# A fused attention and mixture-of-experts kernel: 64 indirect scatters issued four per unit instead of back to back

## What was changed

Before every fourth scatter GpSimd waits for `gu_full`, the count of units whose gate and up TensorE has finished: 8 before the first batch, 23 before the sixteenth and last. The scatters themselves are the same, and so is their order.

```diff
@@ -1291,6 +1291,7 @@
         FIRST, REST = range(0, 6), range(6, 3 * KT)
+        SENDS = 4
 
         def shared(half):
@@ -1743,6 +1744,8 @@
                         for kk in range(TOPK):
                             for t in range(TT):
+                                if t % SENDS == 0:
+                                    pool.wait_ge(S["gu_full"], 2 * GROUPS + (kk * TT + t) // SENDS)
                                 pool.indirect_dma_start(
                                     out=slot_dram, out_offset=bass.IndirectOffsetOnAxis(ap=posi[:, kk, t:t + 1], axis=0),
                                     in_=payload[:, kk, t, :], in_offset=None).then_inc(slot_out, 16)
```

## The computation

```python
xn = layernorm(x)                       # x: [2, 2048, 512], float32
x = x + attention(xn) + ffn(xn)

def ffn(x):                             # 4096 tokens, H = 512, 8 experts
    probs = softmax(x @ w_gate)
    topk_w, topk_ids = top_k(probs, 2)
    topk_w = topk_w / sum(topk_w)
    routed = sum over the two experts of topk_w * (silu(x @ gate_e) * (x @ up_e)) @ down_e
    shared = (silu(x @ w_sh_gate) * (x @ w_sh_up)) @ w_sh_down      # width 1024
    return routed + shared
```

## The kernel as it stood

| what | value |
|---|---|
| time, median of 3 runs | 1453.25 us (1453.04 to 1454.41) |
| profiled execution, its own time | 1454.3 us |
| its span | 1452.6 us |
| busy: TensorE, VectorE, ScalarE, GpSimd | 1319.0, 745.8, 518.3, 441.0 us |
| the 64 scatters (L1746, GpSimd) | first starts at 619.6, last at 702.0; median 958 ns each, and 0.30 us between two |
| a scatter, from issue to landing | 3.2 to 8.6 us, median 4.2 |
| raw load of the first step with scatters, issued | 632.53 and 633.12 us |
| gate and up of the second unit of that step, end | about 634.3 us |
| the same in the next step | 674.10 and 674.72; 674.5 us |

### Profiler output for the unedited kernel

The page is one execution under the profiler, slowest core; times in us unless marked ns, Lnnn a source line. Parts: engine busy times, 40 slices in busy tenths (PEclk is TensorE's granted clock), DMA queues, the critical chain, the costliest instruction groups (busy, mean ns, idle before and its releaser), DMA issues. The chain is left out here.

```text
span 1452.6 us, 30112 instructions
## 1 busy us (share of the span) xinstructions
PE 1319.0 (91%) x10714; PEld 914.3 (63%) x10715; DVE 745.8 (51%) x1679; ACT 518.3 (36%) x1033; POOL 441.0 (30%) x391
## 2 busy tenths in 40 slices
PE   1599999999999986987999989999999979999998
PEld 1467776777667755756677645555555547777775
DVE  4478778787878766842333333333333322323323
ACT  3444444444444425321222234444444421111111
POOL 0333443344333420077200012222112222444433
PEclk9699999999999988999999999999999989999999
DMA  5214423342334235233222433333333332454333
GB/s 167 92 70 150 147 105 126 125 168 105 107 132 168 103 138 198 88 88 89 88 87 88 75 116 116 111 109 113 116 116 113 107 123 77 167 181 174 130 131 117
DMA packets 94525, 174.94 MB, mean 120 GB/s; under 512 B 21504, under 2 KB 27776, under 8 KB 94464
## 3 DMA queue, kind: packets, MB, share of 16 engines
q1 hardware_dynamic: 79008, 136.49, 27.3%
q0 software_dynamic: 13248, 36.78, 8.9%
q10 hardware_dynamic: 2208, 0.82, 0.3%
HBM read 117.28 MB, written 56.77 MB: 120 GB/s over the span
## 5 line engine op out<-in xcount | busy, mean ns | idle before, releaser
L1270 PE MATMUL gu<-xT,WG 128*128 128x256 f16 x3072 | 349.5, 274 | 22.6 <-DMA x1s<-x_dram 12.4
L1270 PEld LDWEIGHTS gu<-xT,WG 128*128 128x128 f16 x3072 | 302.6, 99 | 73.6 <-issue 24.6
L1281 PE MATMUL rgu<-WG,xh 128*128 x876 | 214.8, 382 | 5.4 <-issue 5.4
L1251 POOL DMA_INDIRECT xg<-xn_dram,idx x76 | 72.3, 951 | 408.1 <-DVE idx L1246 392.4
L1288 PE MATMUL yp<-WD,ah 128*128 128x512 f16 x512 | 155.9, 387 | 20.4 <-DVE al L1699 20.4
L1694 DVE SCALAR_TENSOR_TENSOR actv<-gu,up_inv,sg 128x512 f32<-128x512 f32 x64 | 48.0, 749 | 212.4 <-ACT sg L1531 212.2
L1281 PEld LDWEIGHTS rgu<-WG,xh 128*128 128x128 f16 x876 | 86.1, 98 | 95.8 <-issue 12.3
L1531 ACT ACTIVATE sg<-gu,gate_inv 128x512 f32<-128x512 f32 x64 | 43.7, 682 | 266.5 <-PE gu L1270 266.5
L655 PE MATMUL ring<-hh,qkvT 128*128 128x256 f16 x512 | 116.4, 276 | 6.0 <-DVE hl L973 6.0
L655 PE MATMUL ring<-hl,qkvT 128*128 128x256 f16 x512 | 116.3, 275 | 0.0
L1944 DVE TENSOR_TENSOR alr<-rat,ahr 128x256 f16<-128x256 f32 x72 | 30.5, 424 | 160.7 <-ACT ahr L1910 160.7
(11 more groups left out here) (240 smaller groups left out, 2245.2 us busy)
## 6 DMA issues: line engine op xcount, KB each, us to landing
y_dram<-ysb SPq DMA_DIRECT2D x72, 256.0 KB, 3.0
xl<-in_L_attn_x SPq DMA_DIRECT2D x16, 512.0 KB, 4.3
xn_dram<-xn SPq DMA_DIRECT2D x16, 512.0 KB, 6.2
wraw<-in_L_ffn_w_gate_up SPq DMA_DIRECT2D x16, 512.0 KB, 6.5
xT_dram<-x SPq DMA_DIRECT2D x16, 512.0 KB, 2.8
xr<-in_L_attn_x SPq DMA_DIRECT2D x16, 512.0 KB, 5.7
x_dram<-x SPq DMA_DIRECT2D x32, 256.0 KB, 2.1
xT<-xT_dram SPq DMA_DIRECT2D x16, 512.0 KB, 6.3
```

The lines of the kernel that those rows point to most:

```text
L1251: pool.indirect_dma_start(out=xg[:, par], out_offset=None, in_=xn_dram, in_offset=bass.IndirectOffsetOnAxis(ap=idx[:, par, 0:1], axis=0)). ...
L1270: ins = pe.matmul(gu[:, h, f * tokens:(f + 1) * tokens], w[:, kk, b, a0:a0 + P], x[:, kk, a], start=(kk == 0 and (a, b) == PASSES[0]), sto ...
L1281: ins = pe.matmul(gu[bank][:], x(kk, a), w[:, 0, kk, b, :], start=(i == 0), stop=(i == len(done) - 1))
```

## A guess before measuring

Bound by each step's expert weights' load: loads would lose 13 us, as before (12.9 of the scatters' 17.7), while the clock gives back most of 4.8, so 1449.0 us, range 1441 to 1462.

## Timing with the edit

The kernel needs nearly the same time, 0.47% more.

The changed kernel took 1460.23 us, the median of 11 runs (1455.98 to 1464.59), beside 1453.47 us for the kernel before (12 runs, 1450.74 to 1457.24): a ratio of 1.0047, 95% interval 1.0033 to 1.006, so 6.8 us slower. The forecast, 1449.0 us, was 4.5 us faster. The profiled execution of after took 1457.72 us, with a span of 1456.0 us and a mean granted clock of 0.973; before had 1452.6 us and 0.972.

A forecast was written before the change was run, and what follows sets the result against it.

The forecast's parts named there:

- What bounds the stage: While the scatters go out, each step's expert weights' load bounds the kernel, not GpSimd; ScalarE waits behind it, TensorE lacks slack.
- the cost of the scatters before the change: Delay over the first steps under scatters: 5.4, 9.65 and 2.7 us, sum 17.7, of which 12.9 are delay of loads.
- Which scatters do the harm: Those within the load's flight of 10.7 us: eight or nine before, four after, starting just after the load is issued.
- Proportion to the count: Each load's delay goes by its scatters' count: about half of 6.4, so 3.2 us in each of four steps, 13 in all.
- The loads lose as much as before: Spread over four steps, the scatters still delay the weight loads by 13 us in all, against 12.9 before.
- The clock: Behind TensorE's stalls: shorter stalls keep the clock up, giving back most of 4.8 us (stretches of 2.6 and 2.2).
- The other side: Four scatters at a load's head delay it like nine: four delays of 6.4, four clock drops of 2.4, 35 us, 1470 us.

## Review

### Why the prediction was wrong

The cause of the loss: what a step pays for is scatters of 8-byte rows to HBM in flight beside its token store, and back-to-back scatters hit the stores of two steps, scatters in batches of four per unit those of four. With 64 scatters placed to miss the stores, four of them in each of four steps right behind the load's issue, the kernel took 1437.7 us; with those four moved about 8 us earlier, ahead of the store, 1455.1; with all 64 back to back 1453.5 (1452.4 when it was timed beside these two); in the change's batches 1460.2. The store landed in 7.0, 6.0, 5.7 and 4.9 us with the change, and in 2.4, 3.0, 2.1 and 2.1 in the kernel of 1437.7 us.

How the stage's length breaks up, each kernel against the one that took 1437.7 us. A step goes from the end of one wait for the routed expert's weights to the next; what it lost beyond the longer wait is put down to the low clock behind the stall. Each row is one profiled execution:

| | longer waits, the first four loads | all six | low clock | sum |
|---|---|---|---|---|
| before | 4.8, 6.3, 0.1, 0.2 | 12.2 | 2.6, 2.2 | 17.0 |
| the change | 4.4, 4.9, 2.7, 2.7 | 15.1 | 2.9, 1.3, 1.7 | 20.9 |
| four ahead of each store, none right behind the load's issue | 3.9, 2.9, 3.4, 2.8 | 14.1 | 1.8, 1.7, 1.6, 1.7 | 20.9 |

(The first wait of the change, for one, is 14.75 - 10.33 = 4.4; its next step took 684.01 - 643.32 = 40.7 for 669.04 - 636.08 = 33.0, so 7.7, of which 4.9 is the wait and 2.9 the clock.)

In these executions the four scatters at the stores alone lose as much as the whole change. By the medians they lose 17.4 us, and the change some 21 (6.8 more than before, which is itself 14.7 over the kernel of 1437.7 us); where the other 4 us come from was not tried.

- **What bounds the stage: right.** ScalarE stands behind the load, and TensorE has no slack: a longer wait for the weights comes back in the kernel's time. The prediction put the cost of the scatters before the change at 17.7 us; with them out of the way of the stores the kernel was 14 to 15 us faster by its timed runs, and its stage 17.0 us shorter in the trace.
- **Which scatters do the harm: wrong, and this is the step that failed.** The prediction counted the scatters in the load's flight, eight or nine before and four after. The four that it charged, started just after the load's issue, cost nothing (waits of 10.33, 10.51, 10.24 and 9.55 us): their packets started only when the load's last one had. The batch that it left out, started 3.5 us ahead of the token store, cost 3.3 us per load on its own (waits of 14.24, 13.43, 13.65 and 12.36). It never asked what the load queues behind. That was the store, and the trace of before shows it: it landed in 7.2 and 7.4 us in the two steps under scatters and in 2.1 in the two after.
- **Proportion to the count: right in size by accident.** For half the scatters the prediction took half of 6.4, 3.2 us in each of four steps, 13 in all, where the trace shows 3.7 in each and 14.7. The halving is not by count: eight scatters of which four are at the store cost 3.7, the four at the store alone 3.3, back-to-back scatters through store and load 5.5.
- **"The loads lose as much as before": roughly, and it hid the loss.** By the table's measure they lost 12.2 us before and 15.1 after: 2.9 us of the 3.9 us by which the profiled execution's stage is longer.
- **The clock: wrong.** The prediction had shorter stalls keep the clock up and give back most of 4.8 us; that was all of its gain. The stalls of the first two loads shrank only from 6.1 and 7.7 us to 5.7 and 6.3, too little to matter, and a third of 3.9 us was also followed by matmuls at the low clock. The low clock cost 5.9 us, where it had cost 4.8. The length of a stall alone doesn't decide it: stalls of 3.1 and, in a second execution of the same kernel, 3.3 us kept the full clock, while in two of the other kernels stalls of 2.7 and 3.3 us were followed by the low one. The Trainium skill, "TensorE: Matmul & The Clock Gate", Part 1, has the engine fall from 2.4 to 1.2 GHz when it idles between bursts; the trace agrees (0.60 us for a pair of matmuls, 1.03 behind a stall of 5.7, with a granted clock of 0.50).
- **The other side: the right direction, the wrong mechanism and size.** The prediction's bad case was 1470 us, if four scatters at the head of a load cost as much as nine. Those at the head cost none; the loss came from the store.
- **That it varies.** Two profiled executions of the changed kernel were 3.9 and 8.6 us longer in this stage than the one of before, with first waits of 14.75 and 16.98 us. The 6.8 us of the medians is such a mixture, and one profile understated it: its span was only 3.4 us longer.

Why small writes should hold up a large store isn't settled. Shown: the kind of transfer matters. With gathers of 8 bytes from HBM in the very place of the harmful scatters the store landed in 2.3 to 3.2 us and the kernel took 1440.2 us, so it is neither GpSimd's work nor its queue as such. Shown too: packets are slow, and not only completions late. In the changed kernel's first step with scatters 54 packets of 2 KB started from 633.0 to 636.0 us; they took 0.97 us each on average and up to 3.6, against 0.09 at the same offset in a step without scatters. The profile doesn't name a packet's transfer, but by their count they are nearly all the load's: the store has 256 such packets, and the 256th of the step started at 633.3 us, 3.3 us after the store's issue (2.5 in the first step of the kernel that took 1437.7 us). So the store's packets went out nearly as ever and its landing came late, while the load's first packets, behind them, were slow themselves. It is not so in every step: the load's first 64 packets took 0.84, 0.11, 0.48 and 0.49 us on average in the change's four steps, and 0.26, 0.18, 0.20 and 0.15 in the kernel that took 1437.7 us. The Trainium skill, "DMA: Bandwidth & Descriptors", Specifications, says that below 512 bytes the engine does a read-modify-write; that fits a cost of 8-byte writes that 8-byte reads don't have, but no run here tried another size of write. The same page, "Queues, rings and completion order", says that a completion's signal lands only after all earlier writes of its DMA engine, whatever their queue; the store's late landing agrees (7.2 us with four scatters ahead of it, 2.4 without), but that rule alone would not make single packets slow. Whether scatters would slow a load with no store ahead of it was not tried.

### What to carry to other kernels

Before small scattered writes are spread out or moved, look for the large store to HBM that they overlap, and for what is queued behind it: here four 8-byte-row scatters at a step's store cost 3 us of a load's wait, and the same four issued behind the load cost nothing, since their packets then came after the load's. Spreading work that does its harm by overlap, and not by volume, multiplies the harm; choose the places, and check the landing time of every transfer in the stretch, not only of the one that the engine waits for. Placed by that rule, the same 64 scatters made the kernel 15 us faster instead of 7 us slower.

### What the runs showed of the hardware

- Scatters of 128 rows of 8 bytes to HBM, in flight beside a store of 2 x 256 KB, stretch its landing from between 2.1 and 3.6 us to between 4.9 and 8.1. With four of them at the store, packets that started in 4 us kept the DMA engines busy for 0.93 of it and moved 35 GB/s. With gathers of as many rows in their place the store lands in 2.3 to 3.2 us.
- Four such scatters issued 2 us behind a weight load of 1.5 MB don't disturb it: its second half landed in 6.5, 6.1, 6.2 and 5.9 us. Their packets started only when the load's last one had, about 4 us after their issue, so these runs don't say what they would do among the load's packets.
- A stall of TensorE of 2.69 us was once followed by the low clock, and one of 3.34 us was not; in some cases the clock falls only after the matmuls have resumed (behind a stall of 4.37 us 0.60 us for the first pair, then a granted clock of 0.50 from 1.2 us on).
